# A decoder's 64-wide heads: another order of TensorE's and ScalarE's work, and head shares kept in eight copies

**Profiler page.** One profiled execution on the slowest core, in us unless ns is written; L12 is line 12 of the kernel. 1 busy time (PEld: TensorE's weight loads), 2 busy tenths in 40 slices (PEclk: granted clock), 3 DMA queues, 4 the chain that ended last, 5 costly groups with the idle time before them and its releaser, 6 DMA issues. The chain is left out here.

```text
span 3323.2 us, 61622 instructions
## 1 busy us (share of the span) xinstructions
PE 2797.7 (84%) x22348; PEld 1974.9 (59%) x22364; DVE 2140.9 (64%) x5280; ACT 1186.9 (36%) x2390; POOL 1032.2 (31%) x1325
## 2 busy tenths in 40 slices
PE   7588497979998899998884788798776889799998
PEld 5366365547877556666773666436665557455555
DVE  2277464249995566646664775698545556588885
ACT  3133132415553322224552454104300124455554
POOL 1176553100004200003443443375200544333341
PEclk9899698989999999999996999899898579799999
DMA  1100000000002043331001000000396000000000
GB/s 46 50 2 2 28 2 2 0 4 1 0 0 81 28 109 97 97 99 35 1 1 72 6 6 3 15 0 1 82 194 135 0 36 3 1 1 1 1 1 14
DMA packets 45663, 104.69 MB, mean 32 GB/s; under 512 B 5392, under 2 KB 10016, under 8 KB 43808
## 3 DMA queue, kind: packets, MB, share of 16 engines
q1 hardware_dynamic: 45408, 101.26, 11.5%
HBM read 99.13 MB, written 2.11 MB: 30 GB/s over the span
## 5 line engine op out<-in xcount | busy, mean ns | idle before, releaser
L3059 POOL TENSOR_TENSOR L3f_spots<-L3f_spots,L3f_value 128x256 bf16<-128x256 bf16 x256 | 168.8, 695 | 260.9 <-DVE L3f_spots L3217 260.9
L3171 ACT ACTIVATE L3f_expd<-L3f_A,L3f_offset 128x512 f32<-128x512 f32 x256 | 162.2, 684 | 136.0 <-PE L3f_A L3079 136.0
L3235 DVE SCALAR_TENSOR_TENSOR L3f_gated<-L3f_B,L3f_expd 128x1024 f32<-128x1024 f32 x128 | 156.6, 1223 | 67.2 <-ACT L3f_expd L3171 56.4
L2142 DVE TENSOR_TENSOR L1f_h<-L1f_gate,L1f_up_ps 128x512 f32<-128x512 f32 x132 | 90.7, 687 | 134.7 <-ACT L1f_gate L2047 115.6
L2015 PEld LDWEIGHTS L1f_y<-weights,L1f_h 128*128 128x128 f32 x1056 | 138.1, 193 | 63.0 <-issue 57.0
L2732 PE MATMUL L2f_out_y<-weights,L2f_out_h 128*128 128x128 f32 x1024 | 132.8, 286 | 50.2 <-DVE L2f_out_h L2718 49.9
L2047 ACT ACTIVATE L1f_gate<-L1f_gate_ps 128x512 f32<-128x512 f32 x132 | 78.8, 597 | 242.5 <-PE L1f_gate_ps L2001 242.4
L2732 PEld LDWEIGHTS L2f_out_y<-weights,L2f_out_h 128*128 128x128 f32 x1024 | 122.1, 196 | 60.9 <-DVE L2f_out_h L2718 60.9
L3079 PE MATMUL L3f_A<-weights,L3f_simsT 64*128 64x512 f32 x512 | 145.6, 643 | 6.2 <-ACT L3f_expd L3171 6.1
L2718 DVE TENSOR_TENSOR L2f_out_h<-weights,L2f_out_share 128x512 f32<-128x512 f32 x128 | 82.7, 688 | 102.1 <-DMA L2f_out_share<-head_shares 102.0
L3099 PE MATMUL L3f_W<-ident,L3f_gated 128*128 128x128 f32 x1024 | 141.7, 282 | 1.2 <-DVE L3f_gated L3235 1.2
(11 more groups left out here) (672 smaller groups left out, 7290.4 us busy)
## 6 DMA issues: line engine op xcount, KB each, us to landing
L1f_share<-shares SPq DMA_DIRECT2D x128, 256.0 KB, 3.5
L2f_out_share<-head_shares SPq DMA_DIRECT2D x128, 256.0 KB, 8.4
weights<-in_w_L_ffn SPq DMA_DIRECT2D x1, 6432.0 KB, 18.0
weights<-in_w_L_ffn SPq DMA_DIRECT2D x1, 4644.0 KB, 13.9
weights<-in_w_L_ffn SPq DMA_DIRECT2D x1, 2837.0 KB, 9.9
weights<-in_w_L_attn SPq DMA_DIRECT2D x1, 2244.5 KB, 8.2
weights<-in_w_L_attn SPq DMA_DIRECT2D x1, 2112.0 KB, 8.4
weights<-in_w_L_ffn SPq DMA_DIRECT2D x1, 1996.0 KB, 7.5
```

The source lines that it names most:

```text
L2142: v.tensor_tensor(h[:, n % RING, :], gate[:, n % SRING, :], Up[n % 2][:, :], ALU.mult).then_inc(product_ready, 1)
L3059: nc.gpsimd.tensor_tensor(spots[:, g, :, :], spots[:, g, :, :], value[:, g, :].unsqueeze(1).to_broadcast([P, nk, K]), ALU.mult).then_inc(s ...
L3171: nc.scalar.activation(expd[:, p % 2, i, :], A[:, i, :], ACT.Exp, bias=offset[:, b % 2, h:h + 1]).then_inc(exp_ready, 1)
L3235: v.scalar_tensor_tensor(gated[:, p % 2, :, :], B[:, :, :], K + 0.5, expd[:, p % 2, :, :], ALU.is_gt, ALU.mult).then_inc(gated_ready, 1)
```

**Old kernel.**

- median of 3 runs: 3325.21 us (3324.75 to 3325.37)
- profiled execution: 3324.94 us, span 3323.2 us
- busy in the span: TensorE matmul: 2797.7 us (84%)
- TensorE weight load: 1974.9 us (59%)
- VectorE: 2140.9 us (64%)
- ScalarE: 1186.9 us (36%)
- GpSimd: 1032.2 us (31%)

**Reference program.**

```python
def _L2_attn_ref(x, Wq, Wk, Wv, Wo, bo):                 # 16 heads of 64
    q, k, v = (heads(x @ W) for W in (Wq, Wk, Wv))
    logits = jnp.einsum('nhid,nhjd->nhij', q, k) * scale + causal
    out = jnp.einsum('nhij,nhjd->nhid', jax.nn.softmax(logits, axis=-1), v)
    return joined(out) @ Wo + bo

def _L2_xattn_ref(x, context, mask, ...):                 # 16 query heads, one key and value head of 64
    q = heads(xn @ Wq) * scale
    k, v = jnp.split(cn @ Wkv, 2, axis=-1)
    sim = jnp.einsum('bhid,bjd->bhij', q, k) + mask[:, None, :, :]
    out = joined(jnp.einsum('bhij,bjd->bhid', jax.nn.softmax(sim, axis=-1), v)) @ Wout
    ...

def _L2_ffn_ref(x, w_q, w_k, w_gate, value_experts, output_experts):     # 8 heads of 64, 8 experts
    gates = jax.nn.sigmoid(heads(x @ w_gate))
    gm = jax.nn.one_hot(jnp.argmax(gates, axis=-1), EXPERTS, dtype=x.dtype) * gates
    values = jnp.einsum('bhne,ehdk,bnd->bhnk', gm, value_experts, x)
    attn = jax.nn.softmax(causally_masked(q * SCALE, k), axis=-1)
    out = jnp.einsum('bhij,bhjk->bhik', attn, values)
    out = jnp.einsum('bhne,ehkd,bhnk->bhnd', gm, output_experts, out)
    return out.sum(axis=1)
```

**Modification.** In `wide_attention` TensorE turns the probabilities of step n - 2 before the scores of n, and multiplies them with the values after the query and key projections of the step, ahead of the output projection, the norm and the value projection. ScalarE's order of copies and exponentials, and the order of VectorE's and GpSimd's operations on the two halves, change with it. In `expert_values` the shares are stored eight times (512 rows instead of 64, 16 transfers instead of 1), and `paired_experts` reads the shares of one step for all 128 partitions with one transfer from 16 rows, into 8 buffers of one step instead of 4 of two; before, two transfers of 64 partitions each brought two steps.

```diff
--- before.py
+++ after.py
@@ -1069,6 +1069,8 @@
 
             for n in steps:
                 b, j = divmod(n, J)
+                if inside(n - 2):
+                    turn(n - 2)
                 if inside(n):
                     scores(n)
                 ys = summed(n) + (j > 0) if valuesT is None else 0
@@ -1076,18 +1078,16 @@
                 keyed = b + 1 if shared else (b + 1) * J + j
                 if seq(b + 1):
                     query(b + 1, j)
+                    if kv_at(j):
+                        key(b + 1, j, ys, normed_until)
                 if inside(n - 2):
-                    turn(n - 2)
-                if seq(b + 1) and kv_at(j):
-                    key(b + 1, j, ys, normed_until)
+                    values_of(n - 2)
                 if valuesT is None and j == 0 and seq(ys):
                     project(ys, keyed + 1, normed_until)
                 if own_norm and j == J - 1 and seq(b + 2):
                     norm(b + 2, keyed + 1, ys)
                 if values is None and seq(b + 1) and kv_at(j):
                     value(b + 1, j)
-                if inside(n - 2):
-                    values_of(n - 2)
 
         @block.scalar
         def _(act):
@@ -1147,23 +1147,23 @@
 
             for n in steps:
                 b, j = divmod(n, J)
-                if inside(n - 3):
-                    take_out(n - 3)
-                if inside(n - 1):
-                    softened(n - 1, 0)
-                if seq(b + 1):
-                    take_query(b + 1, j)
                 if inside(n - 1):
                     softened(n - 1, 1)
                 if inside(n - 2):
                     take_turned(n - 2, 0)
                     take_turned(n - 2, 1)
-                if seq(b + 1) and kv_at(j):
-                    take_key(b + 1, j)
+                if inside(n - 3):
+                    take_out(n - 3)
+                if seq(b + 1):
+                    take_query(b + 1, j)
+                    if kv_at(j):
+                        take_key(b + 1, j)
                 if own_norm and j == J - 1 and seq(b + 2):
                     take_norm(b + 2)
                 if values is None and seq(b + 1) and kv_at(j):
                     take_value(b + 1, j)
+                if inside(n):
+                    softened(n, 0)
 
         @block.vector
         def _(dve):
@@ -1232,13 +1232,11 @@
                     normalised(b + 2)
                 if inside(n - 1):
                     totalled(n - 1, 0)
+                    totalled(n - 1, 1)
                 if inside(n):
                     greatest(n, 0)
                     if by_pe:
                         lessened(n, 0)
-                if inside(n - 1):
-                    totalled(n - 1, 1)
-                if inside(n):
                     greatest(n, 1)
                     lessened(n, 1)
                 if valuesT is None and j == 0 and seq(summed(n)):
@@ -1279,10 +1277,9 @@
                     root(b + 2)
                 if inside(n - 1):
                     weighed(n - 1, 0)
+                    weighed(n - 1, 1)
                 if inside(n) and not by_pe:
                     lessened(n, 0)
-                if inside(n - 1):
-                    weighed(n - 1, 1)
                 if "bo_all" in w and j == 0 and seq(b):
                     shift(b)
                 if own_norm and J > 1 and j == J - 1 and seq(b + 3):
@@ -2611,8 +2608,12 @@
         @block.sync
         def _(sp):
             sp.wait_ge(turned_ready, 4)
-            sp.dma_start(scratch, turnedw[:, :]).then_inc(stored, 16)
-            sp.wait_ge(stored, 16)
+            for k in range(2):
+                for i in range(8):
+                    sp.dma_start(bass.AP(tensor=scratch.tensor, offset=scratch.offset + (8 * k + i) * NB * P,
+                                         ap=[[16 * NB * P, 32], [1, NB * P]]),
+                                 turnedw[32 * k:32 * k + 32, :]).then_inc(stored, 16)
+            sp.wait_ge(stored, 256)
 
         @block.scalar
         def _(act):
@@ -2677,10 +2678,10 @@
     GROUPS = NB // GB
     CH = 4 * E
     N = GROUPS * CH
-    RING, TILES = 4, 4
+    RING, TILES = 4, 8
     with ExitStack() as ctx:
         m = Names(nc, ctx, layer)
-        share = m.sb("share", [P, TILES, 2, 512])
+        share = m.sb("share", [P, TILES, 512])
         h = m.sb("h", [P, RING, 512])
         Y = [m.ps(f"y{i}") for i in range(2)]
         h_ready, down_done, out_ready = (m.sem(n) for n in ("h_ready", "down_done", "out_ready"))
@@ -2693,15 +2694,13 @@
 
         @block.sync
         def _(sp):
-            for i in range(N // 2):
-                grp, rest = divmod(i, CH // 2)
-                g, e = rest // 4, rest % 4 * 2
-                wait(sp, h_ready, 2 * (i - TILES + 1))
-                for k in range(2):
-                    first = scratch.offset + ((4 * k + g) * E + e) * NB * P + grp * 512
-                    sp.dma_start(share[64 * k:64 * k + 64, i % TILES, :, :],
-                                 bass.AP(tensor=scratch.tensor, offset=first, ap=[[0, 64], [NB * P, 2], [1, 512]])
-                                 ).then_inc(landed[i % TILES], 16)
+            for n in range(N):
+                grp, c = divmod(n, CH)
+                wait(sp, h_ready, n - TILES + 1)
+                sp.dma_start(share[:, n % TILES, :],
+                             bass.AP(tensor=scratch.tensor, offset=scratch.offset + c * 16 * NB * P + grp * 512,
+                                     ap=[[NB * P, 16], [0, 8], [1, 512]])
+                             ).then_inc(landed[n % TILES], 16)
 
         @block.vector
         def _(dve):
@@ -2712,11 +2711,10 @@
 
             for n in range(N):
                 grp, c = divmod(n, CH)
-                tile = n // 2
-                dve.wait_ge(landed[tile % TILES], 32 * (tile // TILES + 1))
+                dve.wait_ge(landed[n % TILES], 16 * (n // TILES + 1))
                 wait(dve, down_done, n - RING + 1)
                 nc.vector.tensor_tensor(h[:, n % RING, :], valuesT[:, c // E, grp * 512:(grp + 1) * 512],
-                                        share[:, tile % TILES, n % 2, :], ALU.mult).then_inc(h_ready, 1)
+                                        share[:, n % TILES, :], ALU.mult).then_inc(h_ready, 1)
                 if c == 5 and grp:
                     added(grp - 1)
             added(GROUPS - 1)
@@ -3456,7 +3454,7 @@
         with ExitStack() as own:
             combine = own.enter_context(nc.sbuf_tensor("combine_heads", [P, NB, 64], F32))
             values = own.enter_context(nc.sbuf_tensor("values", [P, NB, 512], F32))
-            shares = nc.dram_tensor("head_shares", [64, NB * P], F32, kind="Internal").ap()
+            shares = nc.dram_tensor("head_shares", [512, NB * P], F32, kind="Internal").ap()
             valuesT = halves[1][:, columns(9):columns(9) + 64 * P].rearrange("p (c t) -> p c t", c=4)
             normed(nc, "L2f_norm", x, zT, consts)
             head_gates(nc, "L2f_gate", zT, w["gw"], w["order"], combine[:, :, :])
```

**Outcome.** New time over old: 0.9753, so faster.

The changed kernel takes 3245.94 us (median of 4 runs, 3241.25 to 3248.37) against 3325.29: ratio 0.9753, 95% interval 0.974 to 0.9765, 79 us faster. Spans went from 3323.2 to 3243.0 us.

The account below looks back on a forecast made before the run. TensorE was taken to set the pace in the attention stages and, once transfers got cheaper, in the last stage. Savings of 25 + 30 + 4 + 38 = 97 us, with some slips, gave 3232 us, range 3208 to 3268.

Parts of the forecast that it names:

- L2a: Self-attention: TensorE's 0.89 us wait for the key copy goes in each of about 29 full steps, 25 us less.
- L2x: Cross-attention: waits of 1.24 and 1.29 us go for some 14.5 sequences, 37 us, counted as 30 as VectorE is nearly as loaded.
- L2f: Attention of the feed-forward part: 16 steps lose a 0.40 us wait, of which VectorE leaves about 4 us.
- the last stage: Stage waiting for transfers, 176 us: it becomes TensorE's at about 138 us, 38 less.
- slips: Whole kernel: some of the summed 97 us was expected to slip, so 3232 us was forecast; no separate size given.
- The fear that the first exponential at the end of ScalarE's step would hold VectorE back: Attention: VectorE starts 0.5 us later in each of 80 steps; with packets staying at 154 ns, 3365 us; no chance given.
- the price of a transfer: Last stage: packets fall from 154 to 89 ns, so 0.71 us a step, under TensorE's 1.04.
- The cause named for the transfers: Last stage: filling all 128 partitions instead of 64 should bring the 89 ns packet price.

**Why the prediction was right in direction and where its terms missed.**

The kernel came out at 3245.94 us, within the forecast range of 3208 to 3268 and 14 above the 3232 named. Of the gain 25, 30, 4 and 38 us had been forecast for self-attention (L2a), cross-attention (L2x), the attention of the feed-forward part (L2f) and the last stage (L2f_out, which multiplies the attention output by the experts' shares, read back from DRAM); measured were 22.2, 30.6, 8.4 and 22.9. That L2f gave 4 us more than its sum, and that something had been taken off for slips, helped the total.

**The main cause: TensorE no longer waits for ScalarE in attention.** The three attention stages lost 22.2, 30.6 and 8.4 us, 61 of the 84 that the four stages gained (3.3 were lost ahead of them, in an unchanged stage). Before, TensorE stood 0.89 us for the key copy in each step of L2a, and in L2x 1.24 us for the key copy and 1.29 us for the turned probabilities in each sequence; after, these waits are gone from the steady steps and a 66 us stretch of L2x has TensorE busy for 65.18 instead of 53.20 us. The prediction read these waits from the trace, multiplied them by the steps and took something off where VectorE is nearly as loaded: 25 and 30 us for L2a and L2x, close to what was measured. That way of pricing held: a pair of steps went from 15.8 to 13.9 us in L2a and from 13.2 to 10.9 in L2x, 1.9 and 2.2 us less for waits of 1.8 and 2.5.

**It needed both orders.** The prediction credited TensorE's order and treated ScalarE's as going along. TensorE's new order with the other engines' old ones took 3413.82 us (ratio 1.0255). ScalarE then copies the turned probabilities only behind the query copy and the second exponential, and the values products, moved up to the key products, wait for them in nearly every step: 118 us in the three stages, against 67 us for the waits that the new order was to remove. In L2x the granted clock was lower as well (0.88). ScalarE's, VectorE's and GpSimd's new orders with TensorE's old one took 3343.91 us (ratio 1.0049), since the key copy comes later (1.30 instead of 0.89 us of waiting in L2a, 1.65 instead of 1.24 in L2x). With both, ScalarE copies the turned probabilities ahead of the query, and TensorE has scores, query and key to do meanwhile. The fear that the first exponential at the end of ScalarE's step would hold VectorE back did not come true: VectorE was 91% busy in the stretch of L2x.

**L2f brought 8.4 instead of 4 us.** Its steady steps went from 5.44 to about 5.12 us, 16 x 0.32 = 5 us, near the forecast. The rest is at its start, which was not in the sum: from the first score addition to the first transpose it took 12.1 us before and 6.6 after. In the kernel before the third step's scores stood 2.46 us there for VectorE, and the products behind them ran partly at the lower clock; after, the transposes come first. The start of L2f before, then after, at granted clocks of 0.80 and 1.00:

```profile
2273.00:2290.00 17.00, 13.82 (x116) 12.86 (x116) 13.15 (x23) 8.62 (x15) 7.24 (x7) 0.80 0.00 1
```

```profile
2224.00:2241.00 17.00, 15.14 (x155) 13.28 (x152) 14.90 (x28) 10.51 (x19) 8.30 (x9) 1.00 0.00 1
```

**The step that failed is the price of a transfer.** The prediction took 89 ns a packet from an earlier stage that also spreads two rows over all 128 partitions, and from it a last stage that TensorE bounds, 38 us shorter. It came out 22.9 us shorter, and the transfers still set its pace. The 89 ns were read where that stage's queue was 0.24 busy. At its start, where six transfers of 256 KB are issued at once, the queue line of the kernel before reads (1168 to 1182 us):

```profile
q1 hardware_dynamic: 1034, 1.89, 83.6%
```

That is 14 x 16 x 0.836 / 1034 = 181 ns a packet for the same pattern, twice the price. The changed last stage, 0.91 busy, pays 152 x 16 x 0.91 / 18158 = 122 ns:

```profile
q1 hardware_dynamic: 18158, 33.04, 91.0%
```

So a packet's time in a lightly used queue was taken for the price in a full one. The stage came to 152.8 us instead of the 138 forecast.

**The cause named for the transfers was the smaller one.** The prediction held that filling 128 instead of 64 partitions makes them faster. With the old addresses and the new one-step transfers into all partitions the stage took 166.8 us against 174.9: 8 us. With the old transfers of 64 partitions, but reading from the eight copies, whose rows for following steps lie 128 KB instead of 8 KB apart (and the two rows of one step 64 instead of 256 KB), it took 158.4: 16.5 us. Both together measured 22.8 by the same ends (174.9 to 152.1). That the eight copies give 16 rows to read from, instead of two, did nothing that shows: two rows a step from the same copies took 152.5. With the copies and two steps a transfer, filling 128 partitions at a time instead of 64 made 2.4 us (158.4 to 156.0). The Trainium skill, "DMA: Bandwidth & Descriptors", section "Rules for kernel authors", advises one transfer over 128 partitions rather than two over disjoint halves; the 8 us with unchanged addresses and these 2.4 point the same way, though the 8 include the finer grain.

**The stage is still held by how its rows are read.** With 64 different rows in a transfer it took 142.6 us and with 128, none read twice by one transfer, 127.2, close to TensorE's own time (rows of other heads, so only the time counts). Following transfers also shared most of their rows there, so that the repeats within a transfer are the cause is likely but not shown alone. Why the place of the rows and the repeats matter was not tried further: which part of the memory path they load stays open, and so does the share of the finer grain in the 8 us.

**What to carry to other kernels.**

When engines walk fixed orders, price a reorder by the waits that it removes, but check that the engine that makes the inputs makes them in the new order too: half of such a change can cost more than the whole brings (+86 and +16 us alone, -61 together). Take the price of a transfer from a stretch where the queue is as full as it will be, not from a quiet one (89 against 181 ns for one pattern). A small table that is spread over partitions from DRAM was served faster here from copies that set the rows of following steps 128 instead of 8 KB apart, and fastest when no transfer read a row twice; try both, as neither cause was isolated.

**What was not expected of the hardware.**

Rows of the same size and number, read through one queue into the same partitions, came at different rates by where they lie: two rows a step with following steps 8 KB apart took 166.8 us in the last stage, 128 KB apart 152.5 (the two rows of one step 256 and 64 KB apart). With the 8 KB spacing the rate went up and down in the course of each quarter of the stage, which reads the rows of the table in the same order each time: in fortieths of 2317 to 2480 us it stayed between 152 and 175 GB/s for six or seven slices and rose to between 205 and 346 for the next three or four:

```profile
GB/s 168 168 153 165 159 157 260 284 307 175 164 168 166 175 170 153 210 268 278 346 173 167 168 168 175 152 246 253 319 205 156 167 171 169 163 166 224 260 290 107
```

The kernel before, with two transfers of 64 partitions, has the same course (fortieths of 2375 to 2551 us):

```profile
GB/s 173 170 178 167 162 146 197 230 236 239 209 170 177 172 175 154 202 224 222 223 194 176 179 176 171 162 236 230 232 224 175 169 171 170 170 164 243 231 208 4
```

The later rows of the table are served faster than the first ones, although following steps are 8 KB apart in both. So that spacing alone doesn't make the rows slow; what sets them apart was not tried.
